# Pair loops of two expert mixtures written out on TensorE, ScalarE and VectorE

### Which function is being tuned?

```python
x = x + 0.5 * ffn(layernorm(x));  x = x + attn(layernorm(x));  x = x + 0.5 * ffn(layernorm(x))

def ffn(flat):                                   # T = 1024 tokens, D = 256
    scores = sqrt(softplus(flat @ router_w.T))
    _, idx = top_k(scores + expert_bias, 4)
    topv = take_along_axis(scores, idx, 1); topv = topv / (topv.sum(1) + 1e-20)
    out = sum over the 4 chosen experts e of topv * swiglu(flat, gate_w[e], up_w[e], down_w[e])
    return out + swiglu(flat, shared_gate, shared_up, shared_down)

def swiglu(x, wg, wu, wd):
    return silu(clip(x @ wg.T, -7, 7)) * clip(x @ wu.T, -7, 7) @ wd.T
```

### What was edited?

The loops are replaced by straight code for all 63 pairs, so that the pair's number is a constant of the program. Each engine loads eight tile or expert numbers at a time: TensorE between gate_up and down, ScalarE between copy_x and silu, VectorE between clip and add_y. Waits against register values become waits against constants; those of gate_up and down stand ahead of the matmul and no longer on it. The order at the start of a mixture changes slightly on TensorE and ScalarE (one warm stretch of 8 is left out of two).

```diff
-UNROLL = 8
+CHUNK = 8
@@ TensorE
-                def pairs(at, count, turn):
-                    e = experts_of(at, count + 4)
-                    for v in range(count):
-                        turn_hid(at + v, v % 2)
-                        if turn is not None:
-                            turn_x(v, v % XRING, turn + 16 * (v // XRING))
-                        gate_up(at + (v + 2), v % 2, e[4 + v])
-                        down(at + v, v % 2, e[2 + v])
+                experts = {}
+                def load_experts(first):
+                    count = min(CHUNK, NPAIR - first)
+                    values = nc.values_load_multi_w_load_instructions(
+                        e_tab[0:1, bass.ds(first + 2, count)], engines=(mybir.EngineType.PE,), min_val=0, max_val=E - 1,
...
+                    for n in range(count):
+                        experts[first + n] = values[n]
@@
-                pairs(0, PEELED, nth(4))
-                with pe.Fori(0, TURN_ROUNDS) as i:
-                    pe.wait_ge(experts_in, i * GROUP_DONE + 2 * GROUP_DONE)
-                    pairs(i * UNROLL + PEELED, UNROLL, i * (16 * UNROLL // XRING) + nth(4 + PEELED))
-                with pe.Fori(TURN_ROUNDS, ROUNDS) as i:
-                    pairs(i * UNROLL + PEELED, UNROLL, None)
...
+                for j in range(NPAIR):
+                    if f == 0 and j >= CHUNK * FIRST_GROUPS - 4 and j % GROUP == 4 and (j + 4) // GROUP < E // GROUP:
+                        pe.wait_ge(experts_in, ((j + 4) // GROUP + 1) * GROUP_DONE)
+                    turn_hid(j)
+                    if j + 4 < ST:
+                        if j < 2:
+                            pe.wait_ge(xsT_kept, f * ST + j + 3)
+                        turn_x(j + 4)
+                    if j == NPAIR - 2:
+                        shared_down(f, 0)
+                    if j + 2 < NPAIR:
+                        gate_up(j + 2)
+                    if (j + 4) % CHUNK == 0 and j + 4 < NPAIR:
+                        load_experts(j + 4)
+                    down(j)
@@ ScalarE
-                with act.Fori(0, TURN_ROUNDS) as i:
-                    pairs(i * UNROLL + PEELED, UNROLL, True)
-                with act.Fori(TURN_ROUNDS, ROUNDS) as i:
-                    pairs(i * UNROLL + PEELED, UNROLL, False)
...
+                for j in range(NPAIR):
+                    copy_hid(j)
+                    if j + 4 < ST:
+                        keep_x(j + 4)
+                    if j + 3 < NPAIR:
+                        copy_x(j + 3)
+                    if (j + 5) % CHUNK == 0 and j + 5 < NPAIR:
+                        load_tiles(j + 5)
+                    if j + 2 < NPAIR:
+                        silu(j + 2)
@@ VectorE
-                with dve.Fori(0, ROUNDS) as i:
-                    pairs(i * UNROLL + PEELED, UNROLL)
...
+                for j in range(NPAIR):
+                    if j + 2 < NPAIR:
+                        clip(j + 2)
+                    if (j + 2) % CHUNK == 0 and j + 2 < NPAIR:
+                        load_tiles(j + 2)
+                    add_y(j)
+                    if j + 2 < NPAIR:
+                        gate(j + 2)
```

More of the change, by code:

```diff
@@ L32 @@
 POOL_TILES = 2
-UNROLL = 8
+CHUNK = 8
 GROUP, PIECE = 8, 2
 GROUP_DONE = 16 * 2 * (GROUP // PIECE)
[L36 to L41, removed]
+FIRST_GROUPS = 2
 HID = 4 * D
@@ L515, in mixture, with turn_x @@
                 invert(1, k_inverted)
-                def turn_x(s, r, loaded):
-                    pe.wait_ge(xs_in[r], loaded)
+                def turn_x(s):
+                    r = s % XRING
+                    pe.wait_ge(xs_in[r], 16 * (f * n_ring + s // XRING + 1))
                     for k in range(KD):
@@ L523, in turn_x @@
                     mm.then_inc(xs_turned, 1)
[L525 to L531, removed]
-                        skip_runtime_bounds_check_because="an expert's number is a count of at most E, less one")[1]
-                def gate_up(j, u, e):
-                    due = pe.lower_val(j + (base + 1))
+                experts = {}
@@ L537, in gate_up @@
+                def gate_up(j):
+                    u = j % 2
+                    pe.wait_ge(xsT_copied, base + j + 1)
                     for k in range(KD):
-                        mm = pe.matmul(bank[2 + u][:, 0:2 * I], xsT[:, u, k, :], w_gu[:, bass.ds(e, 1), k, :],
+                        mm = pe.matmul(bank[2 + u][:, 0:2 * I], xsT[:, u, k, :], w_gu[:, bass.ds(experts[j], 1), k, :],
                                        start=(k == 0), stop=(k == KD - 1))
-                        if k == 0:
-                            mm.wait_op(xsT_copied, due, "sem-ge")
@@ L543, in gate_up @@
                     mm.then_inc(gu_done, 1)
[L545 to L553, removed]
@@ L555, in pairs, with turn_hid @@
-                def pairs(at, count, turn):
-                    e = experts_of(at, count + 4)
-                    for v in range(count):
-                        turn_hid(at + v, v % 2)
-                        if turn is not None:
-                            turn_x(v, v % XRING, turn + 16 * (v // XRING))
-                        gate_up(at + (v + 2), v % 2, e[4 + v])
-                        down(at + v, v % 2, e[2 + v])
+                def turn_hid(j):
+                    pe.wait_ge(hid_ready, base + j + 1)
+                    pe.transpose(bank[4][:, 0:P], hid[:, j % 2, :], ident[:]).then_inc(hid_turned, 1)
@@ L565, in shared_down, with down @@
+                def down(j):
+                    u = j % 2
+                    pe.wait_ge(hidT_copied, base + j + 1)
+                    pe.matmul(bank[5 + u][:, 0:D], hidT[:, u, :], w_d[:, bass.ds(experts[j], 1), :],
+                              start=True, stop=True).then_inc(y_done, 1)
                 def shared_down(f, b):
@@ L573, in mixture @@
                 if f == 0:
-                    pe.wait_ge(experts_in, 2 * GROUP_DONE)
+                    pe.wait_ge(experts_in, FIRST_GROUPS * GROUP_DONE)
                 pe.wait_ge(pairs_ready, f + 1)
-                e = experts_of(0, 4)
+                load_experts(0)
                 pe.wait_ge(sh_clipped, 2 * (f + 1))
                 warm(16)
[L581 to L588, removed]
@@ L589, in mixture @@
-                pairs(0, PEELED, nth(4))
-                with pe.Fori(0, TURN_ROUNDS) as i:
-                    pe.wait_ge(experts_in, i * GROUP_DONE + 2 * GROUP_DONE)
-                    pairs(i * UNROLL + PEELED, UNROLL, i * (16 * UNROLL // XRING) + nth(4 + PEELED))
-                with pe.Fori(TURN_ROUNDS, ROUNDS) as i:
-                    pairs(i * UNROLL + PEELED, UNROLL, None)
-                last = NPAIR - 1
-                e = experts_of(last - 2, 8)
-                turn_hid(last - 2, last % 2)
@@ L599, in mixture @@
[L599 to L603, removed]
-                        shared_down(f, 0)
-                    down(j, j % 2, e[j - last + 4])
+                turn_x(0)
+                gate_up(0)
+                turn_x(1)
+                warm(8)
+                gate_up(1)
+                pe.wait_ge(xsT_kept, f * ST + 1)
@@ new lines, in mixture @@
+                turn_x(2)
+                pe.wait_ge(xsT_kept, f * ST + 2)
+                turn_x(3)
+                for j in range(NPAIR):
[7 more added lines that the diff above has]
+                    if j == NPAIR - 2:
+                        shared_down(f, 0)
+                    if j + 2 < NPAIR:
[3 more added lines that the diff above has]
+                    down(j)
@@ L770, in mixture @@
                     nc.scalar.activation(sh_g[:, half, :], sh_g[:, half, :], ACT.Silu).then_inc(sh_silu, 1)
[L772 to L778, removed]
-                        skip_runtime_bounds_check_because="a tile's number is a count of at most ST - 1 boundaries")[1]
@@ L781, in copy_x @@
[L781 to L802, removed]
+                def keep_x(s):
+                    act.wait_ge(xs_turned, f * ST + s + 1)
+                    nc.scalar.copy(xsT_all[:, s], bank[s % 2][:, 0:D].rearrange("p (k c) -> p k c", k=KD)).then_inc(xsT_kept, 1)
@@ new lines, in mixture, with load_tiles @@
+                tiles = {}
+                def load_tiles(first):
+                    count = min(CHUNK, NPAIR - first)
+                    values = nc.values_load_multi_w_load_instructions(
+                        t_tab[0:1, bass.ds(first + 1, count)], engines=(mybir.EngineType.Activation,), min_val=0, max_val=ST - 1,
+                        skip_runtime_bounds_check_because="a tile's number is a count of at most ST - 1 boundaries")[1]
+                    for n in range(count):
+                        tiles[first + n] = values[n]
@@ new lines, in copy_x, with copy_hid, silu @@
+                def copy_x(j):
+                    act.wait_ge(xsT_kept, f * ST + min(j + 1, ST))
+                    nc.scalar.copy(xsT[:, j % 2:j % 2 + 1], xsT_all[:, bass.ds(tiles[j], 1)]).then_inc(xsT_copied, 1)
+                def copy_hid(j):
```

(86 more changed lines are left out.)

### What does the profiler show before the change?

The page is one execution under the profiler, slowest core; times in us unless marked ns, Lnnn a source line. Parts: engine busy times, 40 slices in busy tenths (PEclk is TensorE's granted clock), DMA queues, the critical chain, the costliest instruction groups (busy, mean ns, idle before and its releaser), DMA issues.

```text
span 459.8 us, 7847 instructions
## 1 busy us (share of the span) xinstructions
PE 381.8 (83%) x2244; PEld 298.9 (65%) x2245; DVE 303.5 (66%) x825; ACT 199.6 (43%) x586; POOL 185.2 (40%) x202
## 2 busy tenths in 40 slices
PE   5986999999999608877999999876899999999900
PEld 5676788887787507343568657745788887777700
DVE  5489466668777568987116506589566767777747
ACT  2305466665554115447423433224366665454321
POOL 4027655513666426460002000125755531666634
PEclk9987799999999957998899999988599999999965
DMA  7973395551222282000000100010222210222295
GB/s 256 404 282 117 99 295 198 168 170 39 87 80 91 84 262 90 1 1 0 0 0 1 46 0 1 1 47 1 80 83 80 80 46 13 91 80 90 87 286 179
DMA packets 25562, 46.14 MB, mean 100 GB/s; under 512 B 3648, under 2 KB 16064, under 8 KB 25536
## 3 DMA queue, kind: packets, MB, share of 16 engines
q1 hardware_dynamic: 19392, 29.03, 18.8%
q0 software_dynamic: 6144, 16.79, 11.1%
HBM read 34.27 MB, written 11.53 MB: 100 GB/s over the span
## 4 chain that ended last, share of the span: by engine, by line
PE 64%; DVE 17%; DMA 6%; issue 4%; POOL 4%; ACT 3%; SPq 0%; DVEq 0%; POOLq 0%; ACTq 0%
PE bank L538 25%; PE bank L552 12%; PE bank L653 6%; PE bank L660 5%; DVE x_tok L1173 4%; PE bank L547 4%; PE bank L522 3%; PE bank L632 3%; DMA arena<-y_rows 3%; POOL arena L372 3%; DVE arena L996 2%; DVE arena L1197 2%; DVE bn L951 2%; PE bank L434 2%; DMA arena<-n_rows,x_row 1%
## 5 line engine op out<-in xcount | busy, mean ns | idle before, releaser
L538 PE MATMUL bank<-w_gu,arena 128*128 x504 | 133.2, 387 | 0.0
L538 PEld LDWEIGHTS bank<-w_gu,arena 128*128 128x128 f32 x504 | 87.4, 194 | 11.7 <-ACT arena L784 0.8
L389 POOL DMA_INDIRECT y_rows<-arena,y_row x64 | 62.5, 976 | 62.4 <-DVE arena L1131 59.7
L381 POOL DMA_INDIRECT arena<-n_rows,x_row x64 | 62.2, 973 | 44.5 <-PE bank L522 37.9
L1111 DVE TENSOR_SCALAR arena<-bank 128x256 f32<-128x256 f32 x126 | 53.5, 424 | 38.6 <-PE bank L538 36.4
L1131 DVE SCALAR_TENSOR_TENSOR arena<-arena,again,bank 128x256 f32 x126 | 60.5, 480 | 25.4 <-PE bank L552 24.1
L552 PE MATMUL bank<-w_d,arena 128*128 x252 | 75.4, 381 | 0.7 <-ACT arena L788 0.7
L792 ACT ACTIVATE arena<-arena 128x128 f32<-128x128 f32 x126 | 39.0, 309 | 75.4 <-DVE arena L1111 75.2
L434 PE MATMUL bank<-upper,ones 128*128 128x128 bf16 x506 | 37.7, 244 | 20.3 <-DVE var_eps L1191 15.4
L362 POOL TENSOR_TENSOR rstd<-var_eps,neg_half 128x4 f32<-128x4 f32 (+1 forms) x11 | 11.6, 1061 | 105.2 <-DVE var_eps L964 92.1
L552 PEld LDWEIGHTS bank<-w_d,arena 128*128 128x128 f32 x252 | 47.4, 190 | 8.5 <-ACT arena L788 2.2
(11 more groups left out here) (154 smaller groups left out, 479.2 us busy)
## 6 DMA issues: line engine op xcount, KB each, us to landing
w_gu<-in_wgu SPq DMA_DIRECT2D x16, 512.0 KB
arena<-y_rows SPq DMA_DIRECT2D x16, 512.0 KB, 5.9
w_d<-in_wd SPq DMA_DIRECT2D x16, 256.0 KB
n_rows<-n_tok SPq DMA_DIRECT2D x4, 512.0 KB, 5.8
w_sq<-in_wsq SPq DMA_DIRECT2D x5, 256.0 KB, 2.7
x_tok<-in_x SPq DMA_DIRECT2D x2, 512.0 KB, 4.1
arena<-n_rows,x_row POOLq DMA_INDIRECT x64, 2.8
w_key<-in_wkey SPq DMA_DIRECT2D x2, 512.0 KB, 3.7
```

The lines of the kernel that those rows point to most:

```text
L381: nc.gpsimd.indirect_dma_start(out=xs[:, s % XRING, :], out_offset=None, in_=n_dram, in_offset=bass.IndirectOffsetOnAxis(ap=x_row[:, s:s + ...
L389: nc.gpsimd.indirect_dma_start(out=y_dram, out_offset=bass.IndirectOffsetOnAxis(ap=y_row[:, s:s + 1], axis=0), in_=y_all[:, s, :], in_offs ...
L538: mm = pe.matmul(bank[2 + u][:, 0:2 * I], xsT[:, u, k, :], w_gu[:, bass.ds(e, 1), k, :], start=(k == 0), stop=(k == KD - 1))
```

### How fast was the old version?

| what | us |
|---|---|
| median of 3 runs | 461.9 |
| span of the profiled execution | 459.8 |
| busy in the span: PE, DVE, ACT, POOL | 381.8, 303.5, 199.6, 185.2 |
| busy from 100 to 120 us (first mixture): PE, DVE, ACT, POOL | 18.65, 14.70, 10.34, 6.85 |
| busy from 400 to 420 us (second mixture): PE, DVE, ACT, POOL | 18.36, 14.81, 9.70, 12.49 |
| idle of PE before L547 that "issue" ends | 9.3 |

### What happened to the run time?

Run time went up by 5.8%.

The changed kernel takes 489.05 us (median of 4 runs, 488.81 to 490.81) where the kernel before took 461.96 us beside it (461.68 to 462.45). The ratio is 1.0577, 95% interval 1.0549 to 1.0606: 27.1 us slower.

The account below looks back on a forecast made before the run. The prediction took TensorE to set the pace in the pair loops, with the loop boundaries on its path. 461.9 - 13.8 us for boundaries removed + 3.2 us for loads added = 451.3 us, range 448.0 to 456.5.

Parts of the forecast that it names:

- TensorE sets the pace at 1.41 us a pair, and the loop boundaries lie on the path: In the pair loops, TensorE is busy 18.65 of 20 us; each boundary costs 1.22 us, all on the path.
- Removing 16 boundaries brings 13.8 us, and 16 loads of eight give back 3.2 us: At the loop boundaries: 9.3 us idle and 4.5 us slower restart saved; 0.2 us left for each of 16 loads.
- Eight numbers take at most about 1.0 us, since twelve and a branch took 1.54 us: On TensorE between gate_up and down: loading eight takes at most about 1.0 us, of which gate_up hides about 0.9 us.
- VectorE's load is covered by the same 0.2 us: The 0.2 us for each of 16 loads also allows for VectorE's own load delaying a gate; 3.2 us in all.
- The strongest way to the other side: straight code is not fetched fast enough: In three engines' straight code, 126 pairs wait 0.15 us each, 18.9 us, ending at 467 us; slower was given 0.05.

### Why was the prediction wrong?

The prediction said 451.3 us, 10.6 us faster; measured were 489.05 us, 27.1 us slower. The main cause is that every register load of the new code starts off a 16-byte boundary and so takes 1.8 to 1.9 us instead of 0.6 us. With nothing changed but the words at which the tables begin, so that the loads start on 16 bytes, the kernel takes 453.47 us (or 452.25 us from another such word), 35.6 us less than with the change as it was made. (The kernel before took 463.37 us beside the first of these and 461.96 us beside the change, so the difference is good to about 1.4 us.) Conversely, the old loops with their tables shifted off that boundary take 510.75 us instead of 463.37, about 15 us of it because the clock fell to 1.2 GHz after some of the longer stops. In the changed kernel the clock stays at 2.4 GHz while the pairs run.

- *TensorE sets the pace at 1.41 us a pair, and the loop boundaries lie on the path.* Right. The steady pair is 1.40 to 1.41 us after the change too (1.62 us with a token tile turned as well), and with aligned tables the straight code is 9.9 us faster than the loops (453.47 against 463.37 us).
- *Removing 16 boundaries brings 13.8 us, and 16 loads of eight give back 3.2 us.* Right where loads are quick: 10.6 us were forecast, 9.9 us measured with aligned tables. Both terms come out near: what the distances between transpositions of hid exceed those of steady pairs, the first distance of each mixture aside, sums to about 13.9 us in the kernel before and 4.0 us with aligned tables (estimates from the timelines). About 2.2 of the 4.0 us belong to the last load of each mixture, which brings seven numbers.
- *Eight numbers take at most about 1.0 us, since twelve and a branch took 1.54 us.* This is the step that failed. It carried a duration over from loads at words 4, 12, 20, ... to loads at words 2, 10, 18, ... (TensorE) and 1, 9, 17, ... (VectorE) as if only the count mattered. Eight took 1.94 us on TensorE and 1.86 us on VectorE. By the same sum of distances over steady pairs, the loads that were put at 3.2 us cost about 37 us. Gate_up hides about 0.9 us of TensorE's load, so 1.0 to 1.2 us stood open in front of down. VectorE's load had 0.2 us of idle time plus the clip ahead of it to hide in; the chain of waits shows 1.44 us of it on the path, and then a late gate.
- *VectorE's load is covered by the same 0.2 us.* It fell with the load's duration: putting only the tile numbers (VectorE and ScalarE) on the boundary brought back 16.6 us, the expert numbers the other 19.0 us. The loops had all three engines load at the same pair, so that the stops overlapped; the new code has TensorE and VectorE load at different pairs, two pairs apart, and both stops count: with VectorE's made quick, those of TensorE stayed as long as they were.
- *The strongest way to the other side: straight code is not fetched fast enough.* It named the right side with the wrong mechanism. No steady pair became longer (1.41 us, or 1.62 us with a token tile turned), and the straight code as such gains 9.9 us.

The trace before could have given a warning. It lists the loads as TENSOR_LOAD, 0.85 us for the medians on TensorE and VectorE, with their count in the source; it had only aligned starts, where the diff has `first + 2` and `first + 1`, so it held no price for the new ones, and a range as narrow as 448.0 to 456.5 us was not earned.

How the duration goes with count and start, from the loads of these kernels: four, eight and twelve numbers on a 16-byte start take 0.34 (the shortest of TensorE), 0.59 and 0.85 us, about 0.064 us a number; off it, eight and twelve take 1.94 and 2.87 us, about 0.23 us a number. The Trainium skill, in "Runtime: NRT & Kernel Launch", section "Instruction fetch mechanics", gives about 200 ns per register for a TENSOR_LOAD, even in bulk; on that page such loads read HBM, here they read SBUF. The 0.23 us a number off the boundary lies near it; the 0.064 us on the boundary does not, and there the measurement decides.

The count matters as well. Seven numbers on a 16-byte start take 1.06 to 1.07 us on TensorE, more than eight. The ratio of 3.6 between the two prices looks as if four numbers came with one access where the start allows it, and the seven fit that: four for 0.34 us and three at 0.23 us make 1.03 us, an estimate. It stays a reading of the numbers; no run took it apart further.

### What carries over to other kernels?

Before a register load is moved or resized, look at the word it starts on, and keep the start on a multiple of 16 bytes, by padding the table or by loading a few numbers more than are wanted: the unused numbers of the old loops were cheap, and leaving them out moved the starts, which cost 35.6 us. Load a multiple of four numbers: a load of seven took longer than one of eight (1.07 against 0.59 us). Count such a load as an occupant of its engine's queue with its own duration in the trace, and do not take that duration from a load with another start. Where several engines must stop for loads on one chain, stops at different pairs add; stops at the same pair overlapped here, for with loads 2.0 us (TensorE) and 1.9 us (VectorE) longer the loops lost about 2.0 us at each boundary, the part of the clock left out.

### What did the runs show of the hardware that was not expected?

- A register load of eight numbers from SBUF takes 0.55 to 0.60 us in the median when it starts at word 0 or 4 of every eight and 1.77 to 1.94 us when it starts at word 2 (TensorE) or word 1 (VectorE and ScalarE), the tables beginning on 32 bytes. ScalarE's loads of eight took the same in loops and in straight code: 0.548 and 0.549 us on the boundary, 1.758 and 1.766 us off it.
- A load of seven numbers from word 56 or 60 took 1.06 to 1.24 us on the three engines, longer than one of eight (0.55 to 0.60 us in the median).
- In the loops with shifted tables TensorE's stops at the boundaries grew from 0.24 to 0.94 us to between 1.8 and 3.3 us. After ten of the sixteen (2.31 to 3.34 us) the granted clock was 1.2 GHz for 3.4 us, after the six others (two each of 1.82 and 2.43 us, one of 3.21 and one of 3.27 us) it stayed at 2.4 GHz. Four matmuls of gate_up took 1.77 us at the lower clock instead of 1.10 us. In the kernel before it did not fall while the pairs ran.
- The load holds what comes behind it in its engine's queue, but runs while matmuls ahead of it are still at work: in the changed kernel one began at 121.4 us, with gate_up running until about 122.5 us. With 0.59 us a load disappears there, with 1.94 us it does not.
- The releaser that the profile of the changed kernel names in front of a late down, ScalarE's copy, had ended 0.9 us earlier. The wait belonged to a register instruction, which is not counted as busy.
